# Cross-attention and a routed expert layer: the routing of the first 512 tokens done during the attention of the other 512

## What was changed

The first four tiles take the whole way from the turned heads to the scatter while units 9 to 14 run: `EARLY` names seven places between the steps where TensorE works for them, and each takes one place in the order of the maxima's two bank pairs. VectorE does its part after given steps, GpSimd copies the tokens and sends twelve scatters behind unit 13's values, and ScalarE takes the root and the exponents of the gates among those of the attention. The tensors of one half lie in the room of three weight slots, so two pairs of experts are loaded during the attention, seven behind it and three more when the second bias is added. The second block does the same steps for the last four tiles alone. `counts_pad` and `gates` are kept for both halves in the room of the used projection weights.

```diff
-WPRE, WLATE = 5, 7
-WRING = WPRE + WLATE
+WPRE, WLATE, WLAST = 2, 7, 3
+WRING = WPRE + WLATE + WLAST
...
+TURN_HEADS, PROJECT, TURN_X, LOGITS, PREFIX, TURN_WEIGHTS, BIAS_2 = EARLY = [
+    (9, 20), (9, 30), (10, 46), (11, 18), (12, 34), (14, 18), (14, 28)]
+def a_place(u, i):
+    return u * STEPS + i + sum(e < (u, i) for e in EARLY)
+def early_place(e):
+    return a_place(*e) + 1
...
+        NT = QT
+        way = Place(w_pre[:, WPRE * WC:(WPRE + WLAST) * WC])
+        heads_T, xf, xfT = (way.take(NT * D) for _ in range(3))
+        logits = way.take(NT * E)
+        chosen = [way.take(NT * E) for _ in range(TOPK)]
+        works = [way.take(NT * E) for _ in range(TOPK)]
+        work = works[0]
...
+        kept = Place(w_kvq[:])
+        none_before = (NT - 1) * E
+        counts_pad = kept.take((none_before + TILES * E) // 2).bitcast(BF16)
+        gates = [kept.take(TOPK * NT) for _ in range(2)]
...
+        def count_before(pe, dst, i):
+            n = NT * E
+            pe.matmul(dst[:, 0:n], before[:], counts(i), start=True, stop=False)
+            last = (i + 1) * NT - 1
+            for t in range(1, last + 1):
+                o = none_before + (i * NT - t) * E
+                m = pe.matmul(dst[:, 0:n], ones[:], counts_pad[:, o:o + n], start=False, stop=(t == last))
+            return m
...
+        def send_tokens(pool, i):
+            for n in range(NT):
+                for k in range(TOPK):
+                    c = k * NT + n
+                    pool.indirect_dma_start(
+                        out=x_slots_d, out_offset=bass.IndirectOffsetOnAxis(ap=to_slot[:, c:c + 1], axis=0),
+                        in_=xk[k][:, n * (D + 1):(n + 1) * (D + 1)], in_offset=None,
+                        bounds_check=E * CAP - 1, oob_is_err=False).then_inc(s_sent, 16)
...
+                    if u == 11:
+                        pool.wait_ge(s_xf, 1)
+                        for k in range(TOPK):
+                            pool.tensor_copy(by_tile(xk[k], D + 1)[:, :, 0:D], by_tile(xf, D)).then_inc(s_xk, 1)
+                    if u == 14:
+                        pool.wait_ge(s_cleared, 32)
+                        pool.wait_ge(s_xk, TOPK + 1)
+                        pool.wait_ge(s_slots, 1)
+                        send_tokens(pool, 0)
...
+                        if (u, kt) == (9, 24):
+                            act.wait_ge(s_var2, 1)
+                            norm_root(act, stats, half_tiles(0), eps_t[:, 0:1]).then_inc(s_std2, 1)
+                            act.activation(warm[:], eps_t[:], ACT.Exp)
+                        if (u, kt) == (10, 46):
+                            act.wait_ge(s_top, 1)
+                            act.activation(gates[0], gates[0], ACT.Exp).then_inc(s_expg, 1)
...
-                    n, (c, t) = u * STEPS + i, divmod(i, QT)
-                    dve.wait_ge(s_a, u * STEPS + i + 1)
+                    n, (c, t) = a_place(u, i), divmod(i, QT)
+                    dve.wait_ge(s_a, n + 1)
...
+                def early_bank(e):
+                    n = early_place(e)
+                    dve.wait_ge(s_a, n + 1)
+                    return bank(n % 2 * 2)
+                def early_way(u, i):
+                    if (u, i) == TURN_HEADS:
+                        dve.tensor_copy(heads_T, early_bank(TURN_HEADS)).then_inc(s_a_free, 1)
+                    elif (u, i) == PROJECT:
+                        dve.wait_ge(s_bo_done, 1)
+                        add_to_residual(dve, 0, early_bank(PROJECT)).then_inc(s_a_free, 1)
+                        dve.wait_ge(s_a_free, early_place(PROJECT) + 1)
+                    elif (u, i) == (9, 40):
+                        norm_stats(dve, link, resid, stats, half_tiles(0))
+                    elif (u, i) == (10, 20):
+                        norm_moments(dve, stats, half_tiles(0), s_var2)
+                        dve.wait_ge(s_var2, 1)
+                    elif (u, i) == (10, 32):
+                        dve.wait_ge(s_std2, 1)
+                        norm_inverse(dve, link, stats, half_tiles(0))
+                    elif (u, i) == (10, 38):
+                        norm_tiles(dve, resid, xf, stats, half_tiles(0), s_xf)
+                    elif (u, i) == TURN_X:
+                        dve.tensor_copy(xfT, early_bank(TURN_X)).then_inc(s_a_free, 1)
+                    elif (u, i) == LOGITS:
+                        dve.wait_ge(s_small, 16 * 9)
+                        add_gate_bias(dve, early_bank(LOGITS)).then_inc(s_a_free, 1)
+                        dve.wait_ge(s_a_free, early_place(LOGITS) + 1)
+                    elif (u, i) == (11, 26):
+                        best_logits(dve, link)
+                    elif (u, i) == (11, 34):
+                        best_experts(dve, link)
+                    elif (u, i) == (11, 42):
+                        gate_exponents(dve, link, 0)
+                    elif (u, i) == (12, 16):
+                        mark_chosen(dve, link)
+                    elif (u, i) == (12, 24):
+                        link(dve.memset(counts_pad[:, 0:none_before], 0.0))
+                        count_chosen(dve, link, 0)
+                    elif (u, i) == PREFIX:
+                        pick_places(dve, early_bank(PREFIX)).then_inc(s_a_free, 1)
+                        dve.wait_ge(s_a_free, early_place(PREFIX) + 1)
+                    elif (u, i) == (12, 44):
+                        sum_places(dve, link)
+                    elif (u, i) == (13, 16):
+                        write_results(dve, 0)
+                        slots_of(dve, link)
+                        dve.wait_ge(s_slots, 1)
+                    elif (u, i) == (13, 24):
+                        divide_gates(dve, link, 0)
+                    elif (u, i) == (13, 32):
+                        drop_gates(dve, link, 0)
+                        expert_weights(dve, link, 0, 0)
+                    elif (u, i) == (13, 38):
+                        expert_weights(dve, link, 0, 1)
+                    elif (u, i) == (13, 44):
+                        expert_weights(dve, link, 0, 2)
+                        dve.sem_inc(s_wts, 1)
+                    elif (u, i) == TURN_WEIGHTS:
+                        dve.tensor_copy(weights_T, early_bank(TURN_WEIGHTS)[0:E, :]).then_inc(s_a_free, 1)
+                    elif (u, i) == BIAS_2:
+                        add_to_residual(dve, 0, early_bank(BIAS_2)).then_inc(s_a_free, 1)
...
+                        if u >= 9:
+                            early_way(u, i)
...
+                def early_bank(e):
+                    n = early_place(e)
+                    pe.wait_ge(s_a_free, n - 1)
+                    return bank(n % 2 * 2)
+                def early_way(u, i):
+                    if (u, i) == TURN_HEADS:
+                        pe.wait_ge(s_recip, 2 * PAIRS_H)
+                        turn_heads(pe, early_bank(TURN_HEADS), 0).then_inc(s_a, 1)
+                    elif (u, i) == PROJECT:
+                        pe.wait_ge(s_small, 16 * 9)
+                        pe.wait_ge(s_a_free, early_place(TURN_HEADS) + 1)
+                        project_heads(pe, early_bank(PROJECT)).then_inc(s_a, 1)
+                    elif (u, i) == TURN_X:
+                        pe.wait_ge(s_xf, 1)
+                        turn_x(pe, early_bank(TURN_X)).then_inc(s_a, 1)
+                    elif (u, i) == LOGITS:
+                        pe.wait_ge(s_a_free, early_place(TURN_X) + 1)
+                        make_logits(pe, early_bank(LOGITS)).then_inc(s_a, 1)
+                    elif (u, i) == PREFIX:
+                        pe.wait_ge(s_counts, 1)
+                        count_before(pe, early_bank(PREFIX), 0).then_inc(s_a, 1)
+                    elif (u, i) == TURN_WEIGHTS:
+                        pe.wait_ge(s_wts, 1)
+                        turn_weights(pe, early_bank(TURN_WEIGHTS)).then_inc(s_a, 1)
+                    elif (u, i) == BIAS_2:
+                        pe.wait_ge(s_a_free, early_place(TURN_WEIGHTS) + 1)
+                        second_bias(pe, early_bank(BIAS_2)).then_inc(s_a, 1)
...
+                    if 9 <= u < NU:
+                        early_way(u, i)
...
-                for p in range(WPRE, WRING):
-                    load_w(sp, p, *w_slots[p])
+                for p in range(WPRE, WPRE + WLATE):
+                    load_w(sp, p, *w_slots[p])
                 sp.wait_ge(s_sent, 16 * TOPK * TILES)
...
+                sp.wait_ge(s_b2_added, 1)
+                for p in range(WPRE + WLATE, WRING):
+                    load_w(sp, p, *w_slots[p])
...
-                pool.wait_ge(s_xk, TOPK + 1)
-                pool.wait_ge(s_slots, 1)
-                for t in range(TILES):
-                    for k in range(TOPK):
-                        c = k * TILES + t
-                        pool.indirect_dma_start(
-                            out=x_slots_d, out_offset=bass.IndirectOffsetOnAxis(ap=to_slot[:, c:c + 1], axis=0),
```

(228 more changed lines are left out.)

240 lines of the change are left out of this document (57 added, 183 removed).

## What the kernel has to compute

```python
x = x + attention(layernorm(x), ctx, ctx)        # projections w_q, w_k, w_v, w_o, b_o; the context is key and value
scores = Q @ K.T / sqrt(8) + slope[head] * (k_pos - q_pos)
out = (softmax(scores) @ V) @ w_o.T + b_o

xf = layernorm(x)
logits = xf @ gate_w + gate_b
top_l, top_i = top_k(logits, 3)
gates = softmax(top_l)
oh = one_hot(top_i.reshape(-1), 64)
pos = (cumsum(oh, axis=0) * oh).sum(-1) - 1      # place in the expert, tokens in order
valid = pos < 64
buf[expert, pos] = xf[token]                     # places past 64 are dropped
h = gelu(buf @ w1 + b1)
y = h @ w2 + b2
x = x + sum over the three experts of y[expert, pos] * gate * valid
```

## Where the time went without the edit

| | before |
|---|---|
| median of 3 executions | 1295.19 us (1294.64 to 1299.46) |
| profiled execution, its own time | 1294.41 us |
| its span in the profile | 1292.4 us |
| TensorE busy | 1206.1 us, 93% |
| VectorE busy | 1082.9 us, 84% |
| ScalarE busy | 987.0 us, 76% |
| GpSimd busy | 121.0 us, 9% |

### One profiled run, no edit

The page is one execution under the profiler, slowest core; times in us unless marked ns, Lnnn a source line. Parts: engine busy times, 40 slices in busy tenths (PEclk is TensorE's granted clock), DMA queues, the critical chain, the costliest instruction groups (busy, mean ns, idle before and its releaser), DMA issues. The chain is left out here.

```text
span 1292.4 us, 26471 instructions
## 1 busy us (share of the span) xinstructions
PE 1206.1 (93%) x11012; PEld 501.6 (39%) x11013; DVE 1082.9 (84%) x1177; ACT 987.0 (76%) x1770; POOL 121.0 (9%) x120
## 2 busy tenths in 40 slices
PE   7999999999999999999999999999999999732994
PEld 2453333333333333333333333333333334320663
DVE  6999999999999999999999999999999980250444
ACT  3448888888888888888888888888888889610442
POOL 7422000000000000000000000000000000024333
PEclk9989999999999999999999999999999999955997
DMA  4445160101010101010101010000000000331793
GB/s 157 170 154 142 37 188 32 38 20 40 19 40 19 40 19 40 20 39 21 39 20 38 22 37 22 36 23 36 23 35 24 17 1 2 116 125 49 286 381 112
DMA packets 41512, 86.57 MB, mean 67 GB/s; under 512 B 3981, under 2 KB 14292, under 8 KB 40133
## 3 DMA queue, kind: packets, MB, share of 16 engines
q1 hardware_dynamic: 38112, 78.22, 17.1%
q0 software_dynamic: 3280, 6.66, 2.1%
HBM read 70.06 MB, written 17.03 MB: 67 GB/s over the span
## 5 line engine op out<-in xcount | busy, mean ns | idle before, releaser
L667 DVE TENSOR_REDUCE chunk_max<-psum 128x2 f32<-128x988 f32 x832 | 979.0, 1186 | 39.5 <-PE psum L819 14.7
L599 ACT ACTIVATE probs<-psum 128x512 f32<-128x512 f32 x1530 | 829.0, 597 | 120.7 <-PE psum L852 95.3
L852 PE MATMUL psum<-queries,keys 64*128 64x512 f32 x1632 | 577.3, 448 | 3.2 <-ACT probs L599 3.2
L819 PE MATMUL psum<-keys,queries 64*128 64x494 f32 x1664 | 576.3, 441 | 1.6 <-DVE chunk_max L667 1.5
L877 PE MATMUL psum<-probs,vstage 128*32 128x256 f32 x6528 | 521.6, 390 | 1.5 <-ACT acc_copy L605 1.5
L852 PEld LDWEIGHTS psum<-queries,keys 64*128 64x128 f32 x1632 | 239.1, 185 | 333.0 <-ACT probs L599 305.2
L819 PEld LDWEIGHTS psum<-keys,queries 64*128 64x128 f32 x1664 | 233.7, 185 | 27.2 <-issue 15.8
L877 PEld LDWEIGHTS psum<-probs,vstage 128*32 128x32 f32 x6528 | 135.1, 108 | 278.2 <-ACT probs L599 234.1
L461 POOL COPY vstage<-values 128x816 f32<-128x816 f32 x16 | 13.9, 871 | 888.0 <-PE psum L877 881.1
L1127 ACT ACTIVATE vstage<-psum 128x512 f32<-128x512 f32 x32 | 17.5, 595 | 83.3 <-PE psum L1321 50.1
L1228 DVE COPY vstage<-psum 128x128 f32<-128x128 f32 x32 | 9.3, 292 | 53.5 <-PE psum L1321 28.1
(11 more groups left out here) (140 smaller groups left out, 451.5 us busy)
## 6 DMA issues: line engine op xcount, KB each, us to landing
w_late<-in_w SPq DMA_DIRECT2D x34, 512.0 KB, 9.9
w_pre<-in_w SPq DMA_DIRECT2D x30, 512.0 KB, 10.6
keys<-k_d SPq DMA_DIRECT2D x60, 128.0 KB
keys<-k_d SPq DMA_DIRECT2D x60, 120.0 KB
keys<-k_d SPq DMA_DIRECT2D x60, 96.0 KB
keys<-k_d SPq DMA_DIRECT2D x60, 64.0 KB
k_d<-probs SPq DMA_DIRECT2D x4, 768.0 KB, 4.7
x_slots_d<-heads_out POOLq DMA_DIRECT2D x1, 2064.0 KB, 18.2
```

The lines of the kernel that those rows point to most:

```text
L599: act.activation(p_slot(u, kt, h), bank(4 + ring_score(u, kt, h) % SBANKS), ACT.Exp).then_inc(s_exp, 1)
L667: dve.tensor_reduce(chunk_max[:, o:o + 2], src[:, :, 0:AW], AX.X, ALU.max).then_inc(s_a_free, 1)
L819: return pe.matmul(bank((u * STEPS + i) % 2 * 2 + h, AW), queries[u % 3][r, t * P:(t + 1) * P], keys[u % 2][r, k0:k0 + AW], start=True, st ...
L852: pe.matmul(bank(b), keys[u % 2][r, kt * P:(kt + 1) * P], queries[u % 3][r, :], start=True, stop=True).then_inc(s_s, 1)
```

## On the chip

| | before | after |
|---|---|---|
| median | 1295.19 us (1294.35 to 1299.46, 5 runs) | 1283.51 us (1281.47 to 1287.63, 5 runs) |
| profiled execution, its own time | 1294.41 us | 1283.51 us |
| its span | 1292.4 us | 1280.9 us |
| TensorE / VectorE / ScalarE busy | 1206.1 / 1082.9 / 987.0 us | 1211.9 / 1082.5 / 988.8 us |

What follows compares the result with a forecast made beforehand. Two stretches were taken to decide: the serial routing behind the attention and the attention itself, with little free on TensorE and VectorE. 1295.2 - 28 + 14 = 1281 us, range 1272 to 1290.

Steps and rivals of the forecast that it cites:

- The gain of 28 us: Serial routing behind the attention, 68 us: with four tiles left, scatters save 15.5 us and the chain ahead 13 us.
- twelve scatters at 1.30 us: Routing behind the attention: twelve of 24 scatters fall away at 1.30 us each, saving 15.5 us.
- 13 us of the chain ahead of them: Operations ahead of the first scatter, 33.8 us: half the columns or number, fixed costs kept, saves an estimated 13 us.
- That the experts keep their pace: Expert stage: no loss expected, since its twelve weight slots are still full before they are needed.
- The price of 14 us: Attention: the moved half's work on VectorE, TensorE and ScalarE, partly hidden, was put at 14 us.
- drains between linked operations: Attention: some 4 us, counted only in the no-slack sum of 27 us.
- VectorE's pieces: Attention: the moved half brings VectorE about 15 us of work, most pieces under 1 us and eight steps apart.
- The forecast's reason: Attention: the two maxima banks let TensorE run ahead by part of a step, so some of the added work is hidden.
- The two table loads: ScalarE in the attention: two loads of 1.28 us, counted as 3 us in the no-slack sum.
- TensorE's seven places: Attention: the moved half brings TensorE about 5 us of work.
- The way to the other side: Attention without slack: all added work costs 27 us and time stays at 1294 us; within 0.5% was given 0.13.

## Afterwards

### Why the prediction held, and where its price was put wrongly

The forecast was 1281 us as 1295.2 - 28 + 14; measured were 1283.5 us, a gain of 11.7 us.

**Main cause.** The serial routing between the attention and the experts became 28.4 us shorter (68.4 to 40.0 us), and 15.2 us of that were given back in attention units 9 to 14, which had taken 65.0 us each and now take 66.6 to 70.4. With the early work left out of the attention and the short second block kept, the units are at 65.0 us again and the kernel takes 1267.4 us.

**The gain of 28 us** was put together from twelve scatters at 1.30 us (15.5 us) and 13 us of the chain ahead of them. Measured: 15.4 us (29.8 to 14.5 us from the first to the last scatter) and 13.0 us (33.8 to 20.7 us). Halving what depends on width or count and keeping the fixed costs was the right way: on VectorE the addition of the gate bias went from 0.69 to 0.42 us, not to 0.35.

**That the experts keep their pace**, with three of twelve weight slots loaded later, held: 104.75 us before, 104.2 after.

**The price of 14 us** was an estimate for the three engines at once, with a full sum of 27 us (VectorE 15, TensorE 5, table loads 3, drains between linked operations 4) as its strongest rival. It came to 15.2 us. That the two are so near is partly luck, as no part was priced by itself, and the parts are others than were thought:

- *VectorE's pieces* (moments, choice of experts, counts, weights, put in between two steps of the maxima) were the largest item of the forecast. They cost about 4 us for 11 us of busy time. Unit 13, which has 3.8 us of such pieces and nothing else, is 1.6 us longer, and is at 65.0 us with all but 0.4 us of them left out. The forecast's reason, that TensorE can run ahead by part of a step and so hides some, fits the rows, but it is a fixed amount for each piece. Unit 13 after the change, the reductions between its pieces:

```profile
904.94 9.30 DVE L933 TENSOR_REDUCE chunk_max<-psum 128x2 f32<-128x988 f32 x8
...
914.76 9.29 DVE L933 TENSOR_REDUCE chunk_max<-psum 128x2 f32<-128x988 f32 x8
...
924.83 6.85 DVE L933 TENSOR_REDUCE chunk_max<-psum 128x2 f32<-128x988 f32 x6
...
932.50 6.84 DVE L933 TENSOR_REDUCE chunk_max<-psum 128x2 f32<-128x988 f32 x6
...
940.28 8.09 DVE L933 TENSOR_REDUCE chunk_max<-psum 128x2 f32<-128x988 f32 x7
```

At the usual pitch of 1.222 us eight reductions take 9.74 us and six 7.30; here they take 9.30 and 6.85, so 0.45 us is made up behind a piece in either case: two further steps add nothing. The gaps between these rows are 0.52, 0.78, 0.82 and 0.94 us, and from start to start the steps are 0.04, 0.29, 0.34 and 0.45 us longer than 1.222 each: about half a us of a piece is free, and the rest is paid in full.

- *The two table loads* were put at 3 us at the worst. They cost 4.2 us: with the root replaced by a copy, so that no table is changed, unit 10 falls from 70.4 to 66.2 us. ScalarE's stop of 3 us leaves TensorE idle for 2.2 us, and then its granted clock falls from 1.00 to 0.50 for 3.4 us. This second part was not in the forecast. It is some 1.5 us by an estimate from the kernel without VectorE's pieces, whose unit 10 has the same stop without a fall of the clock: it is 1.9 us shorter, and 0.4 of them are the pieces. "ScalarE: Activation LUTs" of the Trainium skill, section "What ACT_TABLE_LOAD costs", gives about 1283 ns for a load and 1380 ns more of drain for each switch. The load agrees (1.28 us); the drain is not seen here, since the load at 714.12 us starts 0.01 us behind the exponents, and both loads with two activations end within 3.1 us. "TensorE: Matmul & The Clock Gate" of the Trainium skill, section "HAM oscillation — how this bites in real kernels", tells of a TensorE that waits, falls to the lower clock and pays for it in the matmuls that follow. The trace agrees in this kernel, with 0.50 behind the pause, and not in the kernel without VectorE's pieces, where the clock stayed at 1.00 behind the same pause.

- *TensorE's seven places* (the spots between the steps where it transposes or multiplies for the routing, each in a bank pair of the maxima) were put at its 5 us of matmuls; the trace has 5.8 us. With VectorE's pieces left out, units 9 and 14 (two places each) are 2.06 and 2.03 us longer, units 11 and 12 (one each) 1.28 and 0.73, so about 7 us with some 0.7 for unit 10. A place costs the longer of two things: TensorE's matmuls there with 0.14 us ahead of them (1.2 to 1.3 us at the three places with 1.1 us of matmuls), or some 0.77 us, which it costs even with a single matmul. With a single one at each place, units 9, 11, 12 and 14 lose only 1.4 us: the three long places fall to 0.77 us, and the other four, at 0.8, stay. The least price is the turn in the two bank pairs: TensorE's next matmul for the maxima then starts 0.05 to 0.06 us behind the end of the reduction that was running, with a single matmul at the place.

Roughly 4 + 4 + 7 make up the 15.2 us; the parts are not independent, since the stop of unit 10 costs more or less as the clock falls or not.

**The way to the other side**, an attention without any slack where all the added work is paid up to 27 us, did not come. The sum was 15.2 us, because some 7 us of VectorE's 11 us of pieces are made up again, and its 4.9 us of reads at the places are not paid on top of TensorE's work there. Its 4 us of drains no row shows: linked operations stand 0.03 to 0.04 us apart in unit 13.

### What to carry to other kernels

Work can be moved from a serial stage into a busy loop at a good rate if it is cut into pieces no longer than what the loop's buffer lets the other engine run ahead, and spaced so that the engine catches up between them: here a piece of up to 0.5 us on VectorE cost nothing, and a longer one what it had beyond that. What costs more than its busy time is whatever stops the loop's chain, such as a table switch on the engine that frees the score banks. Work that takes a turn in a double buffer has a least price, here 0.77 us, so several short turns are better put together into fewer; that was not tried. Read the price per iteration of the loop (here per unit) and not from busy sums: VectorE's 16.1 us of early work and the 15.2 us of price were near each other by chance.

### What the runs showed of the hardware

A pause of TensorE of 2.18 us between full load on both sides had three outcomes in three kernels with the same table switch: the granted clock stayed at 1.00, fell to 0.50 for 3.4 us, or was at 0.50 for 6.8 us. Unit 10 was then 68.5, 70.4 and 71.7 us long (the first without VectorE's pieces, the last with one matmul at each place). The fall did not come at the same moment either: it came 1.7 us behind the end of the pause in the second and 0.2 us ahead of its end in the third. Whether the same kernel changes between these from execution to execution was not tried, but the start of the attention hints at it: there, with the same work in all of them, the low clock lasted some 14 us in the kernel after the change and 7 us in the four experiments (a mean of 0.57 against 0.79 over 90 to 106 us).

An unbroken row of twelve scatters on GpSimd, each 0.98 us at a pitch of 1.29 us, ran beside the attention without making unit 14 or any other longer: with the rest of the early work left out, unit 14 took 65.06 us beside them, and 64.99 us in the kernel before.
